# Attention layers: value matmuls of four heads merged into one burst, and the maxima's rows moved inside SBUF by ScalarE's queue

### What is the reference?

```python
x = x + _L0_attn_b_ref(_layernorm(x, axis=-1), ...)   # rotary
...
x = x + _L1_attn_a_ref(_layernorm(x, axis=-1), ...)   # plain
...
x = x + _L1_attn_b_ref(_layernorm(x, axis=-1), ...)   # cross
# inside, per sequence and head:
scores = jnp.einsum('bhqd,bhkd->bhqk', q, k) * scale
attn = jax.nn.softmax(scores, axis=-1)
out = jnp.einsum('bhqk,bhkd->bhqd', attn, v)
```

### What was edited?

The two bursts of a group (four in the cross layer) become one (two) of twice the matmuls: `values` is called twice in a row. In the two self-attention layers ScalarE copies a group's result one head earlier. The maxima's rows no longer pass through the HBM tensor `bounce_m`: ScalarE, one head after its copy, issues three DMAs, one for each piece, from `a_mrow` (32 partitions of 128 elements) to one partition of `a_qs`. SyncE no longer waits for, writes or reads the maxima.

```diff
 BESIDE = {
-    "rope": dict(values=((1, 0), (3, 0)), group=3, operand=(3, 9), v=6, mrow=4, ...),
-    "plain": dict(values=((1, 0), (3, 0)), group=3, operand=(3, 9), v=6, mrow=4, ...),
-    "cross": dict(values=((1, 1), (2, 0), (2, 1), (3, 1)), group=3, operand=(4,), v=NONE, mrow=5, ...),
+    "rope": dict(values={(1, 0): (0, 1)}, group=2, operand=(3, 9), v=6, mrow=4, ...),
+    "plain": dict(values={(1, 0): (0, 1)}, group=2, operand=(3, 9), v=6, mrow=4, ...),
+    "cross": dict(values={(1, 0): (0, 1), (3, 0): (2, 3)}, group=3, operand=(4,), v=NONE, mrow=5, ...),
 }
...
             if h == 0 and m == 0:
-                eng.wait_ge(mstack, (b + 1) * 16)
+                eng.wait_ge(mstack, (b + 1) * (16 * PIECES))
...
-                    t = VALUES_AT.get((h % GH, m))
-                    if t is not None and h < GH and live(s - 1):
-                        values(s - 1, (par + 3) % 4, NGR - 1, t)
-                    if t is not None and h >= GH and live(s):
-                        values(s, par, h // GH - 1, t)
+                    for t in at["values"].get((h % GH, m), ()):
+                        if h < GH and live(s - 1):
+                            values(s - 1, (par + 3) % 4, NGR - 1, t)
+                        if h >= GH and live(s):
+                            values(s, par, h // GH - 1, t)
...
                 if h == at["mrow"] + 1 and live(s + 1):
                     eng.wait_ge(mrow_ps, s + 2)
-                    after(eng, mwrote, (s + 1) * 16)
+                    after(eng, mstack, (s + 1) * (16 * PIECES))
                     nc.scalar.activation(e.a_mrow[0:MR, :], e.bank_b16[T_BANK][0:MR, 0:P], ACT.Copy).then_inc(mrow_done, 1)
+                if h == at["mrow"] + 2 and live(s + 1):
+                    eng.wait_ge(mrow_done, s + 2)
+                    for c in range(PIECES):
+                        eng.dma_start(qs[STACK + c:STACK + c + 1, (par + 1) % 4, :, :].rearrange("c h t -> c (h t)"),
+                                      e.a_mrow[c * AH * J:(c + 1) * AH * J, :]).then_inc(mstack, 16)
...
-            if live(s + 1):
-                b = s + 1
-                eng.wait_ge(mrow_done, b + 1)
-                after(eng, mstack, b * 16)
-                eng.dma_start(e.bounce_m, e.a_mrow[0:MR, :]).then_inc(mwrote, 16)
-                eng.wait_ge(mwrote, (b + 1) * 16)
-                eng.dma_start(qs[STACK:STACK + M_ROWS, (par + 1) % 4, :, :].rearrange("c h t -> c (h t)"),
-                              e.bounce_m.rearrange("(c g) q -> c (g q)", c=PIECES)).then_inc(mstack, 16)
```

More of the change, by code:

```diff
@@ L955 @@
 BESIDE = {
-    "rope": dict(values=((1, 0), (3, 0)), group=3, operand=(3, 9), v=6, mrow=4, turn=(6, 10), oT=13, out=2, xT=14, xn=12, stats=(0, 2, 3)),
-    "plain": dict(values=((1, 0), (3, 0)), group=3, operand=(3, 9), v=6, mrow=4, turn=(6, 10), oT=13, out=2, xT=14, xn=5, stats=(0, 2, 3)),
-    "cross": dict(values=((1, 1), (2, 0), (2, 1), (3, 1)), group=3, operand=(4,), v=NONE, mrow=5, turn=(8, 12), oT=14, out=NONE, xT=12, xn=10, stats=(3, 5, 6)),
+    "rope": dict(values={(1, 0): (0, 1)}, group=2, operand=(3, 9), v=6, mrow=4, turn=(6, 10), oT=13, out=2, xT=14, xn=12, stats=(0, 2, 3)),
+    "plain": dict(values={(1, 0): (0, 1)}, group=2, operand=(3, 9), v=6, mrow=4, turn=(6, 10), oT=13, out=2, xT=14, xn=5, stats=(0, 2, 3)),
+    "cross": dict(values={(1, 0): (0, 1), (3, 0): (2, 3)}, group=3, operand=(4,), v=NONE, mrow=5, turn=(8, 12), oT=14, out=NONE, xT=12, xn=10, stats=(3, 5, 6)),
 }
@@ L999, in attention @@
     mrow_ps, mrow_done = S("mrow_ps"), S("mrow")
-    mwrote, mstack = S("mwrote"), S("mstack")
+    mstack = S("mstack")
     st_ps = S("st_ps")
@@ L1046, in vacated @@
                 return
-    VALUES_AT = {x: t for t, x in enumerate(at["values"])}
     PIPE = (base - 5, base + NB + 1, base + 4, base + 24, 4)
@@ L1718, in hybrid_kernel @@
         e.bounce_kv = nc.dram_tensor("bounce_kv", [PIECES, P, S_CROSS], BF16, kind="Internal").ap()
-        e.bounce_m = nc.dram_tensor("bounce_m", [PIECES * AH * J, P], BF16, kind="Internal").ap()
         start = setup(e, sem, w)
```

### What did one profiled run look like?

How to read it: one execution, slowest core, us unless ns; L and a number is a source line. 1 busy time by engine, 2 the same in 40 slices (tenths; PEclk the granted TensorE clock), 3 DMA queues, 4 the chain that set the end, 5 groups by cost and what they waited for, 6 DMA issues and landing times.

```text
span 4340.7 us, 103015 instructions
## 1 busy us (share of the span) xinstructions
PE 4031.4 (93%) x29168; PEld 2611.6 (60%) x29168; DVE 3167.7 (73%) x9050; ACT 2476.7 (57%) x5801; POOL 1075.6 (25%) x2197
## 2 busy tenths in 40 slices
PE   7999999899997999998999899999759999999996
PEld 5888888777774555656777555555423434444435
DVE  3667666688886878866888678877656867777848
ACT  3666666455552656665555356666515756666775
POOL 1222222110003445530000144443431111111105
PEclk8999999899996999999999889999966979998999
DMA  3000000000002444430000144444020101010101
GB/s 92 1 0 0 0 0 0 1 1 0 0 0 59 90 88 87 94 66 2 0 0 0 25 95 98 93 90 81 1 42 24 32 25 32 25 32 25 34 8 39
DMA packets 114563, 150.05 MB, mean 35 GB/s; under 512 B 22900, under 2 KB 101916, under 8 KB 102428
## 3 DMA queue, kind: packets, MB, share of 16 engines
q1 hardware_dynamic: 110020, 144.54, 15.7%
q10 hardware_dynamic: 4288, 2.24, 0.2%
HBM read 108.32 MB, written 38.40 MB: 34 GB/s over the span
## 4 chain that ended last, share of the span: by engine, by line
PE 55%; DMA 12%; issue 4%; DVE 4%; POOL 3%; ACT 2%; SPq 1%; DVEq 0%; POOLq 0%; ACTq 0%
PE bank L1108 10%; PE bank L1093 9%; DMA bounce_m<-arena 8%; PE bank L1076 6%; PE bank L633 6%; PE bank L651 6%; PE bank L634 6%; PE bank L1079 3%; PE bank L641 3%; DMA arena<-bounce_m 2%; PE bank L1153 2%; PE bank L1172 1%; DVE arena L1273 1%; DMA bounce<-arena 1%; ACT arena L1203 1%
## 5 line engine op out<-in xcount | busy, mean ns | idle before, releaser
L1203 ACT ACTIVATE arena<-bank 128x512 f32<-128x512 f32 x2048 | 1160.9, 596 | 724.4 <-PE bank L1093 700.4
L1093 PE MATMUL bank<-arena 75*128 75x256 bf16 x4096 | 829.7, 286 | 59.7 <-DMA arena<-bounce_m 43.9
L1275 DVE TENSOR_REDUCE arena<-bank 128x2 f32<-128x512 f32 x1024 | 683.5, 681 | 256.3 <-PE bank L1079 239.2
L1273 DVE TENSOR_REDUCE arena<-bank 128x1 f32<-128x512 f32 x1024 | 670.9, 687 | 257.0 <-PE bank L1076 248.2
L1108 PE MATMUL bank<-arena 128*32 128x256 f32 x8192 | 690.8, 411 | 3.3 <-ACT arena L1211 2.8
L197 POOL TENSOR_TENSOR ln_rstd<-ln_var,neg_half 128x2 f32<-128x2 f32 x256 | 178.8, 698 | 1706.9 <-DVE ln_var L192 1706.0
L698 ACT ACTIVATE arena<-bank,x_w 128x128 f32<-128x128 f32 x1152 | 340.1, 367 | 431.4 <-PE bank L634 429.7
L1093 PEld LDWEIGHTS bank<-arena 75*128 75x128 bf16 x4096 | 401.2, 102 | 294.8 <-issue 74.9
L1076 PE MATMUL bank<-arena 72*128 72x512 bf16 x1024 | 437.8, 430 | 35.3 <-DMA arena<-bounce 20.9
L1079 PE MATMUL bank<-arena 72*128 72x256 bf16 x2048 | 416.9, 290 | 32.2 <-DMA arena<-bounce 25.7
L729 DVE SCALAR_TENSOR_TENSOR arena<-bank,x_w,arena 128x128 f32<-128x128 f32 x1152 | 333.6, 346 | 51.0 <-DVE arena L724 42.8
(11 more groups left out here) (172 smaller groups left out, 6765.6 us busy)
## 6 DMA issues: line engine op xcount, KB each, us to landing
arena<-bounce SPq DMA_DIRECT2D x288, 192.0 KB
arena<-bounce SPq DMA_DIRECT2D x576, 64.0 KB
bounce<-arena SPq DMA_DIRECT2D x160, 192.0 KB, 2.1
x_res<-L_attn_a_x SPq DMA_DIRECT2D x4, 1024.0 KB, 9.4
out<-x_res SPq DMA_DIRECT2D x32, 128.0 KB, 1.7
bounce_m<-arena SPq DMA_DIRECT2D x96, 24.0 KB, 7.7
arena<-bounce_m SPq DMA_DIRECT2D x96, 24.0 KB
w<-L_ffn_w SPq DMA_DIRECT2D x3, 512.0 KB, 6.6
```

What stands on the lines that cost most here:

```text
L1093: x = nc.tensor.matmul(bank[ST + (h * UH + m) % 2][:, t * T:(t + 1) * T], kk, qs[0:STACK + M_ROWS, u4, h, :], start=True, stop=True)
L1203: nc.scalar.activation(weights[:, w0:w0 + 2, :].rearrange("p t q -> p (t q)"), bank[ST + (h * UH + m) % 2][:, :], ACT.Exp).then_inc(exp_do ...
L1273: o = nc.vector.tensor_reduce(e.a_max[:, u, h * J + m:h * J + m + 1], src[:, :], X, ALU.max)
L1275: o = nc.vector.tensor_reduce(e.a_max[:, u, h * J:(h + 1) * J], src[:, :].rearrange("p (t k) -> p t k", k=T), X, ALU.max)
```

### How fast was the old version?

| what | value |
|---|---|
| timed runs, median | 4385.32 us |
| profiled execution, span | 4340.7 us |
| TensorE busy, whole span | 4031.4 us (93%) |
| rotary layer, 1480 to 1880 us: PE, VectorE, ScalarE busy | 388.13, 323.14, 250.88 of 400 us, granted clock 0.97 |
| plain layer, 2560 to 2960 us: the same | 379.95, 324.62, 256.54 of 400 us, granted clock 0.96 |
| cross layer, 3300 to 4100 us: the same | 772.31, 599.05, 524.54 of 800 us, granted clock 0.90 |
| one step, rotary layer (transposes of the maxima at 1701.27 and 1718.45 us) | 17.2 us |
| one step, cross layer (issues to `bounce` at 3707.43 and 3734.72 us) | 27.3 us |
| idle of PE before line 1093 in the rotary window / the plain window | 9.0 / 20.0 us, nearly all until `bounce_m` |
| one exponential (line 1203), one maximum (lines 1275, 1273) | 596 ns; 681, 687 ns |
| one issue to / from `bounce_m` on SyncE | 308 / 231 ns |

### What happened to the run time?

Slower: a run takes 0.99% more time than it did.

The changed kernel takes 4408.06 us (median of 20 runs) against 4397.69 us for the kernel before (20 runs); the ratio is 1.0099, 95% interval 1.0068 to 1.0129. The changed kernel is between 0.2% and 1% slower, where 1.7% faster was forecast. One of its 20 runs took 7472.95 us, at a granted clock of 1.00, and no run here says why; the rest lie between 4387.23 and 4422.22 us.

What follows compares the result with a forecast made beforehand. TensorE, busy 95 to 97% of each attention layer's stretch, was taken as the limit. 113 saved by merging - 60 given back + 40 from the direct move - 20 for ScalarE's issues gave about 75 us less, 4310 us, range 4225 to 4385.

Steps and rivals of the forecast that it cites:

- the price of three DMA issues in a row on ScalarE: Three issues at about 0.23 us each delay exponentials 0.7 us a step; perhaps 0.2 us reaches TensorE, 20 us in all.
- Waits were priced at their own length: TensorE's waits entered at bare length: 0.29 us per added score-pair wait, 43.9 us in total for the maxima's rows.
- The worth of the direct move: Maxima's rows moved directly land well before 7.7 us; about 40 of TensorE's 43.9 us of waits go.
- The merging: In the attention layers, two bursts back to back save one entry and one fill, about 0.22 us; 113 us in all.
- longer rows of score pairs: Four score pairs between merged bursts wait for exponentials, about four more 0.29 us waits a cross-layer step; some 60 us lost.
- The rival: Four-pair rows and ScalarE's issues stall TensorE every group, 1.5 us a cross-layer step; about 4430 us; slower by over 1%: 0.07.

### Why was the prediction wrong?

A gain of 75 us was forecast, to 4310 us with a range of 4225 to 4385 us; the kernel takes 4408.06 us, outside that range and 10 us above the 4397.69 us of the kernel before.

**The main cause: the price of three DMA issues in a row on ScalarE.** This is the term of the forecast that failed. It took 0.23 us for each issue, from another shape of DMA on another engine (the maxima's rows read from HBM, on SyncE), guessed that two score banks would hide all but 0.2 us a step, and put 20 us on the whole. In the trace the three occupy ScalarE for 2.1 us in a row, the next exponential starts late, and TensorE, which may run only two score banks ahead, waits some 1.1 to 1.5 us behind them in a step. Its waits for the exponential sum to 127.5 us; with the same DMAs issued by SyncE they sum to 25.4 us. That kernel, which differs only in the issuer, took 4256.72 us and 0.9633 of the kernel before (0.9571 to 0.9695), where the changed kernel took 1.0099. The two medians are 151 us apart (the profiled executions, 4412.3 and 4256.0 us, 156), or 1.6 us a step in 96 steps: over seven times the 20 us forecast. With the bursts left apart, the same move of the issuer took the median from 4507.01 to 4372.93 us, 134 less, though the latter kernel's runs spread over 3%.

**It is the row, not the sum.** With the three issues still on ScalarE, but one behind each of three heads' exponentials, the kernel took 4271.86 us, 0.9673 of before; with one on ScalarE and two on SyncE, 4253.96 us, 0.9636. One issue of 0.51 us fits beside and behind an exponential; three in a row do not, and in a row each is longer as well (1.58 us for two). Two in a row were not tried.

**Waits were priced at their own length.** This step failed on both sides of the sum. TensorE runs at one of two levels, 2.4 or 1.2 GHz (granted clock 1.0 or 0.5), and in the attention layers nearly every fall to the lower came right behind an idle stretch of 0.9 us or more: 1.46 us of waiting for the exponential, and the next value burst took 1.80 us instead of 1.07; 1.89 us of waiting for `bounce_m`, and it took 1.56 us. "TensorE: Matmul & The Clock Gate" in the Trainium skill says in its Part 1 that the gate is set "based on how busy the PE has been recently", and in its section on a second failure mode that frequent small idle times between groups of matmuls make it swing; the trace agrees, with waits of 1 to 2 us. With such a stretch in it a rotary step of 18.0 us becomes one of 20.0, and, with a wait of over 1.5 us for `bounce_m`, a plain step of 16.0 one of 19 to 21. Not every wait does it: of the changed kernel's waits of 0.9 us or more for an exponential, 9 of 24 in the rotary layer, 2 of 24 in the plain one and 14 of 29 in the cross layer were followed by a fall. With the rows moved by ScalarE and the bursts left apart, the kernel took 4507.01 us (1.0162 of before): its waits for the exponential sum to 45.2 us only, but nine of them in the cross layer, of 1.3 to 1.7 us, are each followed by 48 to 113 us at the lower level. Only part of that is ScalarE's: with the issues on SyncE instead, and the bursts still apart, the cross layer took 1066.8 us in the profiled execution, against 1155.3 with them on ScalarE and 944.3 before.

How the 156 us between the changed kernel and the same with SyncE as issuer divide: adding 1.1, 0.9 and about 1.1 us of undisturbed step over 32 steps each gives 99 us; the rest, by subtraction, is lower clock (0.90 against 0.96 in the cross layer) and steps with further waits.

**The worth of the direct move was undersized.** Forecast: about 40 us, the sum of the waits for the HBM round trip. With the merged bursts in both kernels, replacing the round trip by direct DMAs on SyncE took the median from 4351.77 to 4256.72 us, 95 us, for waits of 60.9 us. The rows land in 2.9 us instead of 7.0 for the first hop alone, and the stretches of low clock behind the waits go with them. The sign was right, and the forecast was less than half of what it gave.

**The merging: the sum nearly right, its terms not.** Forecast: 113 us saved by filling the array less often, 60 us given back to longer rows of score pairs, 53 us in all. With the merged bursts alone the kernel took 4351.77 us against 4419.02, 67 us less (its ratio's interval, 0.9775 to 0.9909, allows 40 to 99). The saving of a merge is real: 1.00 us for one burst against 0.57 us twice and an entry of 0.09. But at full clock it is given back whole. With the direct rows on SyncE in both, undisturbed steps went from 17.2 to 16.9 us, from 15.8 to 16.0 and, in the cross layer, from 27.3 to 28.5. There 1.8 us should go, and 1.2 came instead, so 3.0 us of waits are new: in rows of four pairs one score matmul comes 0.41 us after the other instead of 0.22, and the transpose at line 1176 waits 0.98 us for VectorE in every step where it waited 0.19. By estimate from these numbers, eight such rows a step and the transpose make 2.3 of the 3.0 us. What the merging does give is in the clock of the cross layer. The profiled executions with short bursts were granted 0.90, 0.69 and 0.74 there, with stretches of 11 to 134 us at the lower level inside the layer, most behind one or two idle stretches; those with merged bursts and no block on ScalarE 0.95 and 0.96, with stretches of 4 to 26 us, most of them under 8. That the looser order is what brings the clock back sooner is the likely reading of these profiles; it is not shown, as no run changed it by itself.

**The rival had the mechanism.** The way to a slower kernel that was named, TensorE waiting for the exponentials because of ScalarE's issues and the rows of four pairs, is what happened, and 4430 us was named as its time. The chance set beside it, 7 in 100, was for slower by over 1%; the measured ratio, 1.0099, falls just short of that, among the outcomes given 22 in 100. That the loss stayed so small is luck and not the forecast's working: what the direct move and the merging gave, 162 us together when SyncE issues (4419.02 to 4256.72), about paid for ScalarE's block.

### What carries over to other kernels?

Before moving a DMA's issue to a compute engine, find the same shape of DMA in a trace, multiply by the number in a row, and compare with the slack of the buffers that this engine empties; where it does not fit, issue them one at a time between its instructions or from an engine with nothing on the path behind it. Where TensorE is the limit and its clock moves, price a wait of over a microsecond with the slow stretch that may follow it, not at its length alone. And a saving on the limiting engine counts only if the engines that feed and empty it can follow the denser order: read the undisturbed step, not the burst.

### What was not expected of the hardware?

- A direct DMA of 32 rows of 128 bf16 elements into one partition took its issuer 0.51 us alone, 0.79 us each for two in a row, on ScalarE; on SyncE the median was 0.59 us. The read of the same rows from HBM in one DMA took 0.23 us of issue.
- The step with the least undisturbed time did not give the shortest layer: cross steps of 27.3 us took 944 and 1067 us in all, steps of 28.5 us 919 to 922 us.
- Runs of the kernel before spread from 4324.55 to 4479.41 us, those with merged bursts and direct rows on SyncE only from 4246.45 to 4259.09 us. The time goes with the granted clock of the whole run: of the kernel before, 4382.41 us came at 0.923 and 4465.72 at 0.902. The profiles point to the cross layer as the place where it varies, but only one execution of each kernel has one.
